# Values products in three unbroken runs, maxima in one row, and a reordered head in two small-head attention stages

### What is the reference?

```python
def _L0_xattn_ref(q, k, v, Wq, bq, Wk, bk, Wv, bv, Wo, bo):   # HEADS 16, D_K 8
    qh = (q @ Wq + bq).reshape(B, LQ, HEADS, D_K).transpose(0, 2, 1, 3)
    kh = (k @ Wk + bk).reshape(B, LKV, HEADS, D_K).transpose(0, 2, 1, 3)
    vh = (v @ Wv + bv).reshape(B, LKV, HEADS, D_K).transpose(0, 2, 1, 3)
    scores = jnp.einsum('bhqd,bhkd->bhqk', qh, kh) * scale
    attn = jax.nn.softmax(scores, axis=-1)
    out = jnp.einsum('bhqk,bhkd->bhqd', attn, vh)
    return out.transpose(0, 2, 1, 3).reshape(B, LQ, D_MODEL) @ Wo + bo
...
x = x + _L0_xattn_ref(_layernorm(x), ctx_512, ctx_512, ...)   # x (8, 256, 128), ctx_512 (8, 1601, 64)
x = x + _L0_ffn_ref(_layernorm(x), ...)
x = x + _L1_xattn_ref(_layernorm(x), ctx_512, ...)            # 16 heads of 64
x = x + _L1_ffn_ref(_layernorm(x), ...)
x = x + _L2_xattn_ref(_layernorm(x), ctx_512, ctx_512, ...)   # one head of 128
x = x + _L2_ffn_ref(_layernorm(x), ...)
x = x + _L3_xattn_ref(_layernorm(x), ctx_512, ...)            # 16 heads of 8, as L0, without biases
x = x + _L3_ffn_ref(_layernorm(x), ...)
return x
```

### What was edited?

In the plan, the values products of a unit stand in three groups (chunks 0 and 1, 2 and 3, 4 to 6) at times that no maxima piece shares; the last unit keeps its last chunk apart. The four negated maxima go into one row of the bank and of the query tile, with one copy. The weights of keys and queries are loaded and split for the first head group first, the rest behind; the query projections of groups 1 to 3 (`QA`) come later. Filler products of ones are put ahead of and beside the first ones. In the head, ScalarE, VectorE and GpSimd do their work in another order. At the end of a stage, groups 0 to 2 of the last tile are turned back ahead of time (`TA`), and the load of the square root's table is moved.

```diff
...
+    def load_part(self, sp, n, key, part):
+
+        self.each[key] = self.stack.enter_context(self.nc.semaphore(f"{self.name}_{key}_here"))
+        sp.dma_start(self.tile[n][:, part, :], self.sources[n][:, part, :]).then_inc(self.each[key], 16)
...
         timed += [(head - 3, dict(kind="Q1", g=0)), (head - 2.9, dict(kind="QD", g=0))]
+        timed += [(head - 1 if first else head - 3.1, dict(kind="K", g=0, half=0)), (head - 0.9, dict(kind="K", g=0, half=1)), (head - 0.8, dict(kind="KW"))]
         for h in range(2):
-            timed += [(head - 1 + 0.1 * h, dict(kind="K", g=0, half=h)), (head - 0.5 + 2 * h, dict(kind="K0", half=h))]
-        timed.append((head + 0.5, dict(kind="QA")))
+            timed.append((head - 0.5 + 2 * h, dict(kind="K0", half=h)))
+        timed.append((head + 3.7, dict(kind="QA")))
...
             for h in range(2):
-                timed += [(head + 1.5 + 1.4 * (2 * (n - 1) + h), dict(kind="K", g=n, half=h)), (head + 1.6 + 1.4 * (2 * (n - 1) + h), dict(kind="KD", g=n, half=h))]
-            timed.append((head + 1.7 + 1.4 * (2 * (n - 1) + 1), dict(kind="QD", g=n)))
+                timed += [(head + 1.2 + 1.4 * (2 * (n - 1) + h), dict(kind="K", g=n, half=h)), (head + 1.3 + 1.4 * (2 * (n - 1) + h), dict(kind="KD", g=n, half=h))]
+            timed.append((head + 1.4 + 1.4 * (2 * (n - 1) + 1), dict(kind="QD", g=n)))
         for k in range(len(SIXES)):
-            timed.append((head + 9.9 + 1.4 * k, dict(kind="V", six=k)))
+            timed.append((head + 9.6 + 1.4 * k, dict(kind="V", six=k)))
...
+
+            last = 13.1
...
                 timed += [(base + 2 * k - 2, dict(kind="S", chunk=k, queries=q2, **f)),
-                          (base + 2 * min(k | 1, NCH - 1) + 2.5 + 0.01 * (k % 2), dict(kind="PV", chunk=k, **f))]
+                          (base + (2 * (k | 1) + 2.6 if k < NCH - 3 else last + 1.5 * (k == NCH - 1 and u == G * QT - 1)), dict(kind="PV", chunk=k, **f))]
...
             if f["g"] == G - 1:
-                timed += [(base + KT + 3.6, dict(kind="T", **f)), (base + KT + 6.6, dict(kind="W", **f)), (base + KT + 8.6, dict(kind="O", **f))]
+                turned_back = dict(kind="T", **f)
+                timed += [(base + KT + 3.6, turned_back), (base + KT + 6.6, dict(kind="W", **f)), (base + KT + 8.6, dict(kind="O", **f))]
+                if u == G * QT - 1:
+                    timed.append((base + KT - 1, dict(kind="TA", last=turned_back, **f)))
...
         timed += [(KT * (1.8 + 5.8 * k / len(split.jobs)), dict(kind="E", job=k)) for k in range(len(split.jobs))]
-        incs = {"S": dict(qk=1, ex=1), "PV": dict(pv=1), "M": dict(mm=1, mr=1), "MF": dict(nm=1), "K": {}, "K0": {}, "KD": {}, "V": {}, "QA": {},
+        incs = {"S": dict(qk=1, ex=1), "PV": dict(pv=1), "M": dict(mm=1, mr=1), "MF": dict(nm=1), "K": {}, "K0": {}, "KD": {}, "KW": {}, "V": {}, "QA": {},
                 "Q1": dict(mj=1, mf=1), "QD": {}, "Q2": dict(mj=1, mf=1),
-                "A": dict(ac=1), "T": dict(mj=1, mf=1, rc=1), "W": dict(mj=1, mf=1), "O": dict(mj=1, mf=1), "B": {}, "E": {}}
+                "A": dict(ac=1), "TA": {}, "T": dict(mj=1, mf=1, rc=1), "W": dict(mj=1, mf=1), "O": dict(mj=1, mf=1), "B": {}, "E": {}}
...
                 sp.dma_start(g.ident[:, :], first["ident"]).then_inc(id_in, 16)
-                w.load_each(sp, "wk_a", "wk_b")
-                w.load_each(sp, "wq", "bq", "wv_a", "wv_b", "wo", "bo")
+                for n in ("wk_a", "wk_b", "wq"):
+                    w.load_part(sp, n, n + "0", slice(0, 1))
+                w.load_each(sp, "bq")
+                for n in ("wk_a", "wk_b", "wq"):
+                    w.load_part(sp, n, n + "1", slice(1, G))
+                w.load_each(sp, "wv_a", "wv_b", "wo", "bo")
...
+            def keep_busy(times):
+
+                for k in range(times):
+                    nc.tensor.matmul(ps_m[1][:, 0:P], g.ones[:, :], g.ones[:, :], start=True, stop=True)
             if first:
-                turn()
-            else:
-                for op in turns[0:2]:
-                    project_keys(op)
-                turn()
+
+                pe.wait_ge(ones_made, 1)
+            keep_busy(8 if first else 4)
+            turn()
+            if first:
+                keep_busy(2)
+
+            def turn_back(op, bank, groups):
+
+                taken = g.ident[:, :].rearrange("p (h r) -> p h r", r=W)[:, :, 0:HV]
+                for gg in groups:
+                    r = nc.tensor.matmul(bank[:, gg * HG * HV:(gg + 1) * HG * HV].rearrange("p (h d) -> p h d", d=HV),
+                                         acc[:, gg, op["q"] * P:(op["q"] + 1) * P], taken, start=True, stop=True)
+                return r
...
                     r.then_inc(vj, 1)
+                elif k == "TA":
+
+                    bank_free(pe, op["last"])
+
+                    pe.wait_ge(ac, (G - 1) * QT)
+                    turn_back(op, op["last"]["bank"], range(G - 1))
...
                             pe.wait_ge(xnT_done, 1)
-                            weights_here(pe, "wq")
+                            weights_here(pe, "wq0")
...
                         for j in range(HG):
-                            r0 = W * j + MROW
-                            r = nc.tensor.matmul(op["bank"][r0:r0 + 1, 0:P], negm[:, op["par"], j:j + 1], g.ident16[:, :], start=True, stop=True)
+                            r = nc.tensor.matmul(op["bank"][MROW:MROW + 1, j * P:(j + 1) * P], negm[:, op["par"], j:j + 1], g.ident16[:, :], start=True, stop=True)
...
                         pe.wait_ge(ac, op["u"] + 1)
-                        taken = g.ident[:, :].rearrange("p (h r) -> p h r", r=W)[:, :, 0:HV]
-                        for gg in range(G):
-                            r = nc.tensor.matmul(op["bank"][:, gg * HG * HV:(gg + 1) * HG * HV].rearrange("p (h d) -> p h d", d=HV),
-                                                 acc[:, gg, op["q"] * P:(op["q"] + 1) * P], taken, start=True, stop=True)
+                        r = turn_back(op, op["bank"], range(G) if op["u"] < G * QT - 1 else [G - 1])
...
+                act.wait_ge(ones_made, 1)
+                nc.scalar.activation(warm[:, :], g.ones[:, 0:1], ACT.Sqrt)
...
             nc.scalar.activation(g.std[:, :], g.mv[:, :, 1], ACT.Sqrt, bias=g.cols[:, 0:1]).then_inc(std_done, 1)
-            nc.scalar.activation(warm[:, :], g.cols[:, 0:1], ACT.Exp)
-            weights_here(act, "wk_a", "wk_b")
-            nc.scalar.activation(wk_a[:, :, :], raw_a[0][:, :, :], ACT.Copy)
-            nc.scalar.activation(wk_c[:, :, :], raw_b[0][:, :, :], ACT.Copy).then_inc(wk_cast, 1)
+
+            def keys_cast(part, *names):
+
+                weights_here(act, *names)
+                nc.scalar.activation(wk_a[:, part, :], raw_a[0][:, part, :], ACT.Copy)
+                nc.scalar.activation(wk_c[:, part, :], raw_b[0][:, part, :], ACT.Copy).then_inc(wk_cast, 1)
+
+            def context_high(h):
+
+                act.wait_ge(ctx_in[h], 32)
+                c0, n = HALVES[h]
+                nc.scalar.activation(g.ctx_hi[:, c0:c0 + n], stage[:, c0:c0 + n], ACT.Copy).then_inc(ctx_cast, 1)
+
+            keys_cast(slice(0, 1), "wk_a0", "wk_b0")
...
-
-                act.wait_ge(turned, NT)
-                nc.scalar.activation(g.xnT[:, 0, :], turn_bank[:, 0:S], ACT.Copy).then_inc(xnT_done, 1)
-                for h, (c0, n) in enumerate(HALVES):
-
-                    act.wait_ge(ctx_in[h], 32)
-                    nc.scalar.activation(g.ctx_hi[:, c0:c0 + n], stage[:, c0:c0 + n], ACT.Copy).then_inc(ctx_cast, 1)
+                context_high(0)
+            else:
+                keys_cast(slice(1, G))
+
+            act.wait_ge(turned, NT)
+            nc.scalar.activation(g.xnT[:, 0, :], turn_bank[:, 0:S], ACT.Copy).then_inc(xnT_done, 1)
+            if first:
+                context_high(1)
...
                 elif k == "QA":
+                    nc.scalar.activation(warm[:, :], g.cols[:, 0:1], ACT.Exp)
...
                     act.wait_ge(mj, at(op, "mj"))
-                    for j in range(HG):
-                        r0 = W * j + MROW
-                        r = nc.scalar.activation(q16[r0:r0 + 1, op["g"], j, op["q"] * P:(op["q"] + 1) * P], op["bank"][r0:r0 + 1, 0:P], ACT.Copy)
-                    r.then_inc(mf, 1)
+                    nc.scalar.activation(q16[MROW:MROW + 1, op["g"], :, op["q"] * P:(op["q"] + 1) * P],
+                                         op["bank"][MROW:MROW + 1, 0:N].rearrange("p (j q) -> p j q", j=HG), ACT.Copy).then_inc(mf, 1)
...
                     nc.scalar.activation(acc[:, op["g"], op["q"] * P:(op["q"] + 1) * P], ps_o[:, 0:P], ACT.Copy).then_inc(ac, 1)
+                    if op["u"] == G * QT - 1:
+                        root_ready(nc, g)
...
             plan.run(emit)
-            root_ready(nc, g)
...
             if first:
+                nc.vector.memset(g.ones[:, :], 1.0).then_inc(ones_made, 1)
                 nc.vector.memset(g.ones2[:, :], 1.0)
```

(53 more changed lines are left out.)

### What did one profiled run look like?

One profiled execution on the slowest core, in us unless ns is written; L12 is line 12 of the kernel. 1 busy time (PEld: TensorE's weight loads), 2 busy tenths in 40 slices (PEclk: granted clock), 3 DMA queues, 4 the chain that ended last, 5 costly groups with the idle time before them and its releaser, 6 DMA issues. The chain is left out here.

```text
span 610.1 us, 10377 instructions; the slowest of 8 cores (603.0 to 610.1 us)
## 1 busy us (share of the span) xinstructions
PE 471.5 (77%) x3866; PEld 241.1 (40%) x3866; DVE 344.0 (56%) x723; ACT 314.4 (52%) x534; POOL 311.3 (51%) x234
## 2 busy tenths in 40 slices
PE   1889999836456899999999822485866999899586
PEld 0343444515322345555545422222543443344354
DVE  4497877127736756565563037233653877773274
ACT  4477888611443254444444403332654777887543
POOL 3499967005300287877778800030352999862024
PEclk9999999955565999999999955556895999999799
DMA  8200221050001000000000000001001001310000
GB/s 189 67 1 3 70 71 28 2 108 1 0 0 35 1 2 0 1 1 1 1 1 1 1 12 0 1 1 59 1 6 51 2 2 40 92 57 22 2 1 10
DMA packets 10623, 14.42 MB, mean 24 GB/s; under 512 B 3451, under 2 KB 5506, under 8 KB 10446
## 3 DMA queue, kind: packets, MB, share of 16 engines
q1 hardware_dynamic: 10254, 12.94, 7.8%
q10 hardware_dynamic: 320, 0.82, 0.6%
HBM read 13.62 MB, written 0.13 MB: 23 GB/s over the span
## 5 line engine op out<-in xcount | busy, mean ns | idle before, releaser
L698 DVE TENSOR_REDUCE a_mx<-a_ps_m 128x1 f32<-128x512 f32 x192 | 126.8, 688 | 42.6 <-PE a_ps_m L473 42.0
L585 ACT ACTIVATE a_prob<-a_ps_s 128x1024 f32<-128x1024 f32 (+1 forms) x112 | 105.1, 960 | 27.3 <-PE a_ps_s L432 25.1
L1311 DVE TENSOR_REDUCE a_mx<-a_ps_m 128x1 f32<-128x400 f32 (+1 forms) x128 | 69.8, 571 | 41.4 <-PE a_ps_m L1195 40.1
L1258 ACT ACTIVATE a_prob<-a_ps_s 128x1024 f32<-128x1024 f32 (+1 forms) x56 | 53.5, 961 | 71.5 <-PE a_ps_s L1172 70.7
L1361 POOL TENSOR_TENSOR a_sum_w<-a_sum_w,a_prob 128x1024 f32<-128x1024 f32 x32 | 75.2, 2350 | 12.2 <-ACT a_prob L1258 9.3
L473 PE MATMUL a_ps_m<-a_k,a_q 128*128 128x512 f16 (+1 forms) x256 | 74.9, 345 | 3.4 <-POOL a_q L760 1.9
L432 PE MATMUL a_ps_s<-a_q,a_k 128*128 128x512 f16 (+1 forms) x208 | 63.5, 381 | 10.4 <-ACT a_q L615 9.9
L452 PE MATMUL a_ps_o<-a_prob,a_v 128*9 128x128 f32 (+1 forms) x1664 | 64.2, 274 | 0.0
L1184 PE MATMUL a_ps_o<-a_prob,ctx_v 128*64 128x256 f32 (+1 forms) x416 | 52.0, 387 | 0.0
L1357 POOL TENSOR_TENSOR a_sum_w<-a_prob 128x1024 f32<-128x1024 f32 x8 | 18.9, 2358 | 64.8 <-ACT a_prob L1258 64.8
L452 PEld LDWEIGHTS a_ps_o<-a_prob,a_v 128*9 128x9 f32 (+1 forms) x1664 | 35.5, 90 | 34.7 <-issue 27.9
(11 more groups left out here) (369 smaller groups left out, 788.0 us busy)
## 6 DMA issues: line engine op xcount, KB each, us to landing
a_raw_w<-in_f_wg SPq DMA_DIRECT2D x7, 256.0 KB, 5.1
a_raw_w<-in_f_wu SPq DMA_DIRECT2D x7, 256.0 KB, 3.2
a_raw_w<-in_f_wd SPq DMA_DIRECT2D x7, 256.0 KB, 3.2
weights<-in_a_wk_a SPq DMA_DIRECT2D x2, 256.0 KB, 6.7
weights<-in_a_wq SPq DMA_DIRECT2D x2, 256.0 KB, 7.6
weights<-in_f_we SPq DMA_DIRECT2D x1, 512.0 KB
weights<-in_a_wq SPq DMA_DIRECT2D x1, 512.0 KB, 5.7
weights<-in_a_wo SPq DMA_DIRECT2D x1, 512.0 KB, 8.5
```

The lines of the kernel that those rows point to most:

```text
L585: nc.scalar.activation(prob[0:n, m % PB, 0:width], op["slot"][0:n, 0:width], ACT.Exp).then_inc(ex, 1)
L698: nc.vector.reduce_max(mx[:, op["par"], op["j"], op["piece"]:op["piece"] + 1], bank[:, 0:n], AX.X).then_inc(mr, 1)
L1258: nc.scalar.activation(prob[0:n, m % PB, 0:width], ps_s[m % SB][0:n, 0:width], ACT.Exp).then_inc(ex, 1)
L1311: nc.vector.reduce_max(mx[:, op["q"], op["j"], op["piece"]:op["piece"] + 1], ps_m[(op["count"]["mm"] - 1) % MB][:, 0:n], AX.X).then_inc(mr, 1)
```

### How long did it take before?

| | before |
|---|---|
| time, median of 3 | 611.2 us (609.99 to 612.45) |
| profiled execution | 611.92 us, span of its slowest core 610.1 us |
| TensorE, busy | 471.5 us (77%) |
| VectorE, busy | 344.0 us (56%) |
| ScalarE, busy | 314.4 us (52%) |
| GpSimd, busy | 311.3 us (51%) |
| 75 to 90 us, in the first small-head stage | TensorE 14.01, VectorE 11.90, ScalarE 13.07, GpSimd 9.35 us of 15 |
| 90 to 105 us | TensorE 14.52, VectorE 12.04, ScalarE 12.62, GpSimd 11.44 us of 15 |
| 0 to 15 us, its head | TensorE 2.76, VectorE 6.62, ScalarE 7.41, GpSimd 5.55 us of 15 |

### What happened to the run time?

Run time went down by 3.1%.

The changed kernel takes 591.93 us (median of 4, 591.56 to 594.35), the kernel before 611.77: ratio 0.9688, 95% interval 0.9668 to 0.9708. The span of the profiled execution falls from 610.1 to 590.1 us.

What follows compares the result with a forecast made beforehand. TensorE was taken to bound the steady part of the small-head stages, busy about 14.5 of 15 us. Units 13, heads 7.5 and tails 2.4 summed to 23 us saved, so 588 us, range 577 to 599.

Steps and rivals of the forecast that it cites:

- The price of a run: Small-head units: merging values products saves about 0.22 us a merge; seven pieces in three runs give 0.9 us a unit.
- The price of the copies: Small-head units: one copy of the maxima, four times as long, in place of four saves 0.35 us a unit.
- The sum for the units: Some 14 units at 1.2 us each: 17 us, 13 kept as three chunks in a row hold up the next exponential.
- The heads: Starts of both small-head stages: 4 us gained in the first and 3.5 in the second, 7.5 in all.
- moved behind: In each head, six query projections, 2.77 us, moved from between the first two maxima products; part of the heads' 7.5 us.
- The warmer engine: Heads: TensorE leaves the slow rate of 0.63 us per 512-column product; part of the heads' 7.5 us, no separate size.
- The tails: Stage ends: turning back of 1.05 us shrinks by about 0.7, a table load moves off: 1.2 us each, 2.4.
- The way to the slow side: Units: three-chunk runs starve ScalarE and VectorE, losing 1.5 us a unit, and fillers delay the head: 618 us; slower 0.05.
- a floor that is near: Small-head units: VectorE needs 8.9 us a unit, which limits how far the unit's 10.7 us can fall.

### Why was the prediction right, and where it was off?

The prediction was 588 us in a range of 577 to 599; 591.93 was measured.

**What the change gains, it gains in the units, and mostly by merging the values products.** The interval from one unit to the next fell from 10.65 to 9.44 us. With the values products alone put back into seven runs it is 10.24 us and the kernel takes 599.5; with four copies of the maxima alone it is 9.85 us and 598.9; with both put back 10.65 us and 605.5. So the merge is worth 0.80 us a unit and the single copy 0.41, in every combination; together 13.5 us of the kernel's time, of 19.8.

**That the total fell so near the forecast is in part luck.** Of the 23 us forecast, units were to give 13, heads 7.5 and tails 2.4; they gave 15.7, 1.8 and 0.6, and 1.7 more came mostly from an untouched stage. The units' 15.7 hold 1.9 us of a stall of the kernel before, which went too when only heads and tails were changed. Without these 3.6 us the misses in heads and tails would show in full, though the time would still lie in the range.

**The price of a run was nearly right.** The prediction took 0.22 us for each merge, 0.9 us for four, from two rows of 16 instructions beside one of 32; 0.80 was measured. With seven, four and three runs a unit the interval was 10.24, 9.57 and 9.44 us: 0.22 and then 0.13. These products write 9 rows in each of four column groups, the others the whole array. The Trainium skill, "TensorEngine Tiling (Array Packing)", Key Properties, states that a change of tiling mode drains TensorE; this case's trace agrees in that each further run costs time on TensorE, which is busy for all of a unit's 9.44 us, though no run here separates the drain from the first weight load of a run.

**The price of the copies was right.** It said 0.35 us a unit, 0.41 was measured. One copy of 512 values took 587 ns, one of 128 took 268, and four one after the other 1.09 us; the length costs less than the count. The Trainium skill, "ScalarE: Activation LUTs", What ACT_TABLE_LOAD costs, gives 186 ns plus 0.833 ns an element for an activation with immediate operands on 128 partitions. An estimate from that is 613 and 293 ns; the trace, with one partition, lies about 25 ns below both.

**The sum for the units was right, its reason was not:** the prediction kept 13 us of 17, and 13.5 was measured between the kernel with both parts put back and the changed one. The reason given for the reduction, that three chunks in a row hold up the next exponential, is visible only as 0.24 us of waiting in front of one exponential a unit. Two other things cut the sum. The first interval of each stage fell by only 0.6 to 0.7 us, and units beside the loads of expert weights, for which ScalarE now waits, take 9.6 to 10.9 us in the place of 9.44.

**The heads failed: 7.5 us were forecast, 1.8 came.** In the second head the first maxima product did start 5.1 us sooner after the stage's first statistics (6.50 us for 11.56), but the fifth only about 1.1 us sooner (16.82 for about 18.0), and from there to the negated maxima it took 7 us as before. The step that failed is "moved behind": the query projections, 2.77 us, moved from behind the first maxima product to behind the fourth, not behind the chain. And the change put in a wait of its own: the split of the weights of groups 1 to 3 stands on VectorE behind two maxima and the second half of the keys, and TensorE waits for it. Rows of the second head of the changed kernel:

```profile
450.80 0.39 PE L504 MATMUL a_ps_m<-a_k,a_q 128*128 128x512 f16 x1
...
453.53 0.61 DVE L702 SCALAR_TENSOR_TENSOR a_wk_b<-a_wk_c,cols,weights 66x384 f16<-66x384 f16 x1
...
454.19 0.61 PE L416 MATMUL a_ps_s<-ctx_a,a_wk_a 128*128 128x512 f16 x1 [2.27 <-DVE a_wk_b L702]
...
457.69 2.77 PE L515 MATMUL a_ps_s<-xnT,weights 128*128 128x256 f32 x6
...
461.12 0.60 PE L504 MATMUL a_ps_m<-a_k,a_q 128*128 128x512 f16 x2
```

With that split taken first the second head fell by 3.5 us, to 20.4: the wait was gone, and TensorE kept its high rate, so that the projections took 1.46 us for 2.77. That shows the wait as the cause of the missing gain in that head. The first head fell by 1.2 us only; what else held it is not shown.

**But the shorter head did not shorten the kernel.** With the split first it took 592.06 us, as one unit of the second stage then took 12.4 to 14.8 us: ScalarE stood 3.65 us for a load of expert weights that GpSimd had released late. The prediction never asked what the engine off the path, GpSimd, would do to a stage that runs sooner.

**The warmer engine was worth nothing to the heads.** It was part of their forecast gain. Without the filler products that were to keep TensorE at its high rate the heads took 32.5 and 23.7 us, with them 32.6 and 23.9.

**The tails failed by a term that was left out: 2.4 us forecast, 0.6 measured.** In the first, the way from the last accumulator's copy to the last sum fell from 3.45 to 2.78 us and the way from there to the next stage from 1.55 to 0.96, which makes the 1.2 us predicted. But two things ahead of that copy got longer. The turning back done ahead is not free: its six products of 0.75 us stand in front of the last unit's last values. And the values of chunks 2 and 3, whose time in the plan went from 8.5 to 8.6, now tie with the output projection of the tile before and come behind it; TensorE waits 0.79 us there for ScalarE's copy. Rows of the kernel before and of the changed kernel, first stage:

```profile
116.97 1.06 PE L452 MATMUL a_ps_o<-a_prob,a_v 128*9 128x128 f32 x32
...
117.96 0.49 PE L524 MATMUL a_ps_m<-weights,a_onT 128*128 128x128 f32 x2
```

```profile
107.79 0.46 PE L560 MATMUL a_ps_m<-weights,a_onT 128*128 128x128 f32 x2 [0.79 <-ACT a_onT L672]
...
108.17 1.06 PE L483 MATMUL a_ps_o<-a_prob,a_v 128*9 128x128 f32 x32
...
109.41 0.75 PE L448 MATMUL a_ps_m<-ident,a_acc 128*128 128x36 f32 x6
...
110.09 1.28 PE L483 MATMUL a_ps_o<-a_prob,a_v 128*9 128x128 f32 x40
111.44 0.28 ACT L666 ACTIVATE a_acc<-a_ps_o 128x128 f32<-128x128 f32 x1 [1.24 <-PE a_ps_o L483]
```

From the last negated maxima to this copy it is 12.47 us, where it was 11.72. With the values products alone at their old times they stand ahead of the projection again, and it is 11.93 us; the tails are then 16.3 us, for 16.6 and 16.8 in the changed kernel and 17.0 before.

**The way to the slow side did not come:** three chunks in one run did not starve ScalarE and VectorE; a unit's interval fell to 9.44 us, of which TensorE is busy for all, VectorE for 8.0 and ScalarE for 8.1. The 8.9 us that the prediction took as VectorE's need, and so as a floor that is near, was too high: the first interval of the second stage is 8.3 us.

### What carries over to other kernels?

Count how often the stream of TensorE changes between products on column groups and products on the whole array: here each further run of column-group products cost 0.13 to 0.22 us, and putting pieces side by side in the order of issue was a gain without a byte or a product less. Carry small per-head values through one row and one copy where a reader waits for the last of several. Before you shorten a head, ask which engine feeds the stage from off the path, and whether an engine that works in order will wait for it.

### What did the runs show of the hardware that was not expected?

The granted clock is listed as 1.00 for the first 30 us of the kernel before, yet products of 512 columns took 0.63 us until about 28.8 us and 0.38 behind it; the low of the two levels (1.2 GHz) is to be read from the durations there. In the changed kernel, with fillers, the products behind the wait of 2.44 us, at 19.03 us, are fast and those from about 20.5 to 23.8 us slow again; here the granted clock shows it, with 0.66 as the mean from 20 to 25 us. In the second head, with the split of the weights taken first, which removed the wait there, products stayed at 0.38 us from 449.4 us on.
